# An FFN loop: PSUM emptied by four ScalarE copies, then one VectorE operation in SBUF

## The chip, the cores and the metric

The kernel runs on all 8 cores of one Trainium2 chip. Each core computes one of the 8 sequences of the batch, with its own copy of the weights; the cores don't exchange anything. The time is that of the slowest core, in microseconds (us), and a kernel's time is the median over its runs.

## The reference

Two "macaron" layers on x of shape (8, 2048, 1024). Each is half an FFN, attention, half an FFN, so there are four FFN calls and two attentions. What matters here is the FFN:

```python
def _L0_ffn_ref(x, w1, conv_w, conv_b, w2):      # x: layer-normed
    h = bit_linear(x, w1)                         # 1024 -> 4096
    h = depthwise_conv1d(h.transpose(0, 2, 1), conv_w, conv_b)   # 3 taps along the sequence
    h = h.transpose(0, 2, 1)
    h = jax.nn.silu(h)
    return bit_linear(h, w2)                      # 4096 -> 1024
```

bit_linear quantizes its input to 8 bits per token (scale 127 / max|x|) and its weight to -1, 0, 1.

## The kernel before

The work is written engine by engine as small functions, one after the other, each a block of its own on its engine; the helper class TK counts semaphores (wait, inc; `T.sw` is an engine's wait for its own last counted instruction). An engine executes its instructions in the written order, so the order of the functions in the code is the order of the work.

The program runs through: quantization of the first layer's weights, FFN f0a, attention, FFN f0b, the second layer's weights, f1a, attention, f1b. `ffn_call` (from L432 on) has a first phase, which this study is about, and a second phase. The first phase works with the hidden dimension on the partitions: the 4096 hidden units are 32 blocks of 128 (ST = 32, index c), and a tile has the 2048 tokens of the core as its columns. One pass of the loop over c, with the names and lines of the profile:

- `tA` (L625, TensorE): 32 bf16 matmuls (4 column blocks of 512 times 8 slices of the contraction) into one of two PSUM tensors, pmA for even c, pmB for odd c. Block c waits until the reader of block c - 2 has emptied its tensor (`ev_t[c - 2]`). The weights come in two halves into one SBUF tensor wslA; the second half is loaded from c = 16 on, when block 15 no longer needs the first.
- `v1` (VectorE): four scalar_tensor_tensor at L637, (PSUM + nw1) * alB, that is a correction per hidden unit and the scale per token, into the single SBUF tensor sA. Then the convolution from sA into sZ0 or sZ1: L654 (middle tap and bias), L659 (left tap), L665 (right tap; its count is `sh_t[c]`). At last L673, a running maximum acc of the squares zsq of block c - 2.
- `s2` (ScalarE): Silu in place (L683) of block c - 1, for which it waits for `sh_t[c - 1]`, and the store of it to DRAM (g_silu), a DMA on ScalarE's queue.
- `gq1` (GpSimd, L696): zsq = z * z of block c - 1 after its Silu. L719 is the same for the last block, L708 the last Silu, L729 the last two maxima.

All tensors named are float32, but the matmul operands. sA is one tensor, sZ and zsq are two each. Behind the loop L743 to L756 turn the maxima with TensorE and reduce them.

The second phase (L901, GpSimd: scale; L914 to L923, VectorE: quantize; L940, TensorE: matmuls) is not changed. It matters here only because VectorE and GpSimd work side by side in it: L901 multiplies two SBUF tensors, L917 takes two SBUF inputs. L1469, L1473 and L1632, which the rows below show, are ScalarE copies from PSUM in the two attentions.

Of the kernel before, what the change touches and what calls it, by code (L numbers as in the profile page):

```python
# [10 lines left out]
ALU = mybir.AluOpType  # L11
# [3 lines left out]
TT, ST, KC, NPAIR = S // P, DH // P, D // P, HDS // 2  # L15
# [7 lines left out]
NW1 = 144  # L23
# [47 lines left out]
def build_program():  # L71
# [28 lines left out]
    stats = nc.alloc_sbuf_tensor("stats", [P, 352], F32)  # L100
# [13 lines left out]
    blk = es.enter_context(nc.Block())  # L114
    T = TK(nc)
# [316 lines left out]
    def ffn_call(L, tag):  # L432
        snap0 = T.snap()
        with contextlib.ExitStack() as ces:
            aS = ces.enter_context(contextlib.ExitStack())
            xqT = aS.enter_context(nc.sbuf_tensor(f"xqTF{tag}", [P, KC * S], BF16))
            alB = aS.enter_context(nc.sbuf_tensor(f"alBF{tag}", [P, S], F32))
# [142 lines left out]
            with contextlib.ExitStack() as a1:  # L580
                sA = a1.enter_context(nc.sbuf_tensor(f"sA{tag}", [P, S], F32))
# [7 lines left out]
                pms = [pmA, pmB]  # L589
# [11 lines left out]
                mm_t, ev_t, base_t, sh_t, silu_t, dss_t = [], [], [], [], [], []  # L601
                gq_t, mx_t = [], []
                half_loaded = [w1_loaded, None]
                for c in range(ST):
                    if c == 16:
                        def syw1b(sy_):
                            T.wait(sy_, "sy", "te", mm_t[15])
                            for hh in range(2):
                                T.dma(sy_, "sy", "dls", out=wslA[:, hh * 8192:(hh + 1) * 8192],
                                    in_=g_wq[0][:, 16384 + hh * 8192:  # L610
                                                16384 + (hh + 1) * 8192])
                        blk.sync(syw1b)
                        half_loaded[1] = T.cnt["dls"]

                    def tA(te, c=c):
                        if c == 0:
                            T.wait_all(te, "te", snapA)
                        T.wait(te, "te", "dls", half_loaded[c // 16])
                        if c >= 2:
                            T.wait(te, "te", "ve", ev_t[c - 2])  # L620
                        pm = pms[c % 2]
                        cc = c % 16
                        for nb in range(4):
                            for k in range(KC):
                                ins = te.matmul(  # L625
                                    pm[:, nb * 512:(nb + 1) * 512],
                                    wslA[:, k * 2048 + cc * P:k * 2048 + (cc + 1) * P],
                                    xqT[:, k * S + nb * 512:k * S + (nb + 1) * 512],
                                    start=(k == 0), stop=(k == KC - 1))
                        mm_t.append(T.inc(ins, "te"))  # L630
                    blk.tensor(tA)

                    def v1(ve, c=c):
                        T.wait(ve, "ve", "te", mm_t[c])
                        for nb in range(4):
                            T.sw(ve, "ve")
                            ins = T.inc(ve.scalar_tensor_tensor(  # L637
                                sA[:, nb * 512:(nb + 1) * 512],
                                pms[c % 2][:, nb * 512:(nb + 1) * 512],
                                stats[:, NW1 + c:NW1 + c + 1],  # L640
                                alB[:, nb * 512:(nb + 1) * 512], ALU.add, ALU.mult),
                                "ve")
                        ev_t.append(ins)
                        if A1_LEVEL < 1:
                            sh_t.append(ev_t[-1])
                            return
                        z = sZ[c % 2]
                        if c >= 2 and A1_LEVEL >= 2:
                            T.wait(ve, "ve", "se", silu_t[c - 2])
                            T.wait(ve, "ve", "dss", dss_t[c - 2])  # L650
                        if c >= 2 and A1_LEVEL >= 3:
                            T.wait(ve, "ve", "ge", gq_t[c - 2])
                        T.sw(ve, "ve")
                        T.inc(ve.tensor_scalar(z[:], sA[:],  # L654
                                               convw_sb[:, 3 * c + 1:3 * c + 2],
                                               convb_sb[:, c:c + 1],
                                               ALU.mult, ALU.add), "ve")
                        T.sw(ve, "ve")
                        T.inc(ve.scalar_tensor_tensor(z[:, 1:S], sA[:, 0:S - 1],  # L659
                                                      convw_sb[:, 3 * c:3 * c + 1],  # L660
                                                      z[:, 1:S], ALU.mult, ALU.add),
                              "ve")
                        T.sw(ve, "ve")
                        sh_t.append(
                            T.inc(ve.scalar_tensor_tensor(z[:, 0:S - 1], sA[:, 1:S],  # L665
                                                          convw_sb[:, 3 * c + 2:3 * c + 3],
                                                          z[:, 0:S - 1], ALU.mult,
                                                          ALU.add), "ve"))
                        if c >= 2 and A1_LEVEL >= 3:
                            T.wait(ve, "ve", "ve", acc_init)  # L670
                            T.wait(ve, "ve", "ge", gq_t[c - 2])
                            T.sw(ve, "ve")
                            mx_t.append(T.inc(ve.tensor_tensor(  # L673
                                acc[:], acc[:], zsq[c % 2][:], ALU.max), "ve"))
                    blk.vector(v1)

                    def s2(se, cc=c - 1):
                        if A1_LEVEL < 2 or cc < 0:
                            return
                        T.wait(se, "se", "ve", sh_t[cc])  # L680
                        z = sZ[cc % 2]
                        T.sw(se, "se")
                        silu_t.append(T.inc(se.activation(z[:], z[:], AF.Silu), "se"))  # L683
                        T.sw(se, "se")
                        dss_t.append(T.dma(se, "se", "dss", out=g_silu[cc], in_=z[:]))
                    blk.scalar(s2)

                    def gq1(ge, cc=c - 1):
                        if A1_LEVEL < 3 or cc < 0:
                            return  # L690
                        if cc < 2:
                            T.wait_all(ge, "ge", ge_snapA)
                        T.wait(ge, "ge", "se", silu_t[cc])
                        if cc >= 2:
                            T.wait(ge, "ge", "ve", mx_t[cc - 2])
                        gq_t.append(T.inc(ge.tensor_tensor(  # L696
                            zsq[cc % 2][:], sZ[cc % 2][:], sZ[cc % 2][:], ALU.mult),
                            "ge"))
                    blk.gpsimd(gq1)
# [35 lines left out]
                for i in range(TT if A1_LEVEL >= 3 else 0):  # L735
                    def tmx(te, i=i):
                        if i == 0:
                            T.wait(te, "te", "ve", mx_t[ST - 1])
                            T.wait(te, "te", "ve", ev_t[ST - 1])
                        if i >= 2:  # L740
                            T.wait(te, "te", "ve", red_t[i - 2])
                        tp2_t.append(
                            T.inc(te.transpose(  # L743
                                pmA[:, (i % 2) * 512:(i % 2) * 512 + P],
                                acc[:, i * P:(i + 1) * P], ident_f[:]), "te"))
                    blk.tensor(tmx)

                    def vmx(ve, i=i):
                        T.wait(ve, "ve", "te", tp2_t[i])
                        T.sw(ve, "ve")  # L750
                        T.inc(ve.tensor_copy(
                            sA[:, 0:P],
                            pmA[:, (i % 2) * 512:(i % 2) * 512 + P]), "ve")
                        T.sw(ve, "ve")
                        red_t.append(
                            T.inc(ve.tensor_reduce(  # L756
                                stats[:, SC2 + i:SC2 + i + 1],
                                sA[:, 0:P], AX.X, ALU.max), "ve"))
                    blk.vector(vmx)
# [969 lines left out]
    if N_SUBLAYERS >= 1:  # L1729
        ffn_call(0, "f0a")  # L1730
    if N_SUBLAYERS >= 2:
        attn_l0()
    if N_SUBLAYERS >= 3:
        ffn_call(0, "f0b")
# [59 lines left out]
```

How the kernel before makes its waits and increments, by code:

```python
    def inc(self, instr, n, amount=1):  # L38
        instr.then_inc(self.sem[n], amount)
        self.cnt[n] += amount
        return self.cnt[n]
# [1 line left out]
    def wait(self, eng, ename, n, val):  # L43
        if val <= 0:
            return
        self.maxwait[n] = max(self.maxwait[n], val)
        if self.lastw.get((ename, n), -1) >= val:
            return
        eng.wait_ge(self.sem[n], val)
        self.lastw[(ename, n)] = val
```

## Time and profile before

| what | us |
|---|---|
| median of 2 runs | 11818.8 |
| the two runs | 11760.11 and 11877.48 |
| the profiled execution | 11847.28 |
| its span (slowest core, core 4) | 11845.7 |
| spans of the 8 cores | 11772.4 to 11845.7 |

The span is the time from the first to the last instruction of a core; the profiled execution took 1.6 us more. Busy shares of the span: TensorE 68%, VectorE 39%, ScalarE 20%, GpSimd 13%. They are averages over stages with different limits: the first phases of the FFN calls lie at 643 to 1085, 5375 to 5811, 6917 to 7356 and 10839 to 11276 us. In the rows PE is TensorE's matmuls, DVE VectorE, ACT ScalarE, POOL GpSimd. A row of the timeline may merge several instructions (x4); its length then runs from the first start to the last end. In brackets stands how long the engine had been idle before, and who released it.

### The profile page before, as it was taken

What the parts mean: (1) busy time and instruction counts of PE and PEld (TensorE: products, weight loads), DVE (VectorE), ACT (ScalarE), POOL (GpSimd) and SP (SyncE); (2) the same over time, 40 slices, a digit from 0 to 9 for tenths busy, and PEclk for the clock granted to TensorE, in tenths of its full rate; (3) what the DMA queues carried; (4) which work ended last, traced back from release to release, by engine and by line L of the source; (5) the groups of instructions that cost most, each with busy time, mean ns of one, the idle gap of its engine ahead of it and who ended that gap; (6) DMA issues with size and microseconds to landing.
All of it is one profiled execution on the core that took longest, in us unless ns stands there. A gap on an engine that the chain in (4) does not pass through costs nothing.

```text
span 11845.7 us, 83057 instructions; the slowest of 8 cores (11772.4 to 11845.7 us)
## 1 busy us (share of the span) xinstructions
PE 8041.1 (68%) x27412; PEld 4438.6 (37%) x27412; DVE 4648.1 (39%) x5551; ACT 2369.0 (20%) x4432; POOL 1498.2 (13%) x1017
## 2 busy tenths in 40 slices
PE   0065767776999999846572155657799999883656
PEld 0022222332777677322221022222476777531222
DVE  4587741111110110148776587750101111017966
ACT  0121022222333333012100122021333333102200
POOL 0022510000000000002252012520000000000244
PEclk9777867777555555767776577868655555586877
DMA  6312210001000000001225312210000000000232
GB/s 211 115 75 96 77 32 32 32 32 41 15 11 11 22 11 1 14 14 78 96 75 179 140 47 109 77 45 27 23 4 8 4 4 4 15 14 29 93 95 83
DMA packets 134609, 619.99 MB, mean 52 GB/s; under 512 B 17193, under 2 KB 17737, under 8 KB 102250
## 3 DMA queue, kind: packets, MB, share of 16 engines
q1 hardware_dynamic: 73258, 270.45, 7.2%
q0 software_dynamic: 36736, 159.67, 4.2%
q10 hardware_dynamic: 24192, 184.56, 3.8%
q8 instruction: 225, 3.69, 0.1%
q14 instruction: 198, 1.62, 0.1%
HBM read 403.19 MB, written 209.85 MB: 52 GB/s over the span
## 4 chain that ended last, share of the span: by engine, by line
PE 49%; DVE 26%; DMA 10%; issue 6%; ACT 5%; POOL 2%; DVEq 1%; ACTq 0%; POOLq 0%; SPq 0%
PE pmLL L1391 7%; PE psS0L L1183 6%; PE psC0L L1169 5%; PE pmW L1299 5%; PE psC2L L1169 4%; PE psS2L L1183 4%; PE psC3L L1169 4%; PE psC1L L1169 4%; DMA g_wq<-wslP 1%; PE pmL1b L1618 1%; PE pmL1a L1554 1%; ACT L1201 1%; DVE sAf1b L637 1%; DVE sAf0b L637 1%; DVE sAf0a L637 1%
## 5 line engine op out<-in xcount | busy, mean ns | idle before, releaser
L1214 DVE TENSOR_TENSOR pr00L<-pr00L,maskt 128x128 f32<-128x128 f32 x128 | 37.4, 292 | 2826.6 <-ACT pr10L L1201 2826.6
L1299 PE MATMUL pmW<-woS,ctT 128*128 128x512 f32 x1024 | 556.4, 706 | 124.3 <-DVE ctT L1284 69.5
L382 ACT ACT_TABLE_LOAD x6 | 7.7, 1283 | 3030.4 <-DMA g_wq<-wslP 1301.5
L1201 ACT ACTIVATE pr00L<-psS0L,stats 128x256 f32<-128x256 f32 x576 | 273.0, 474 | 1035.2 <-PE psS1L L1183 1033.6
L1201 ACT ACTIVATE pr01L<-psS2L,stats 128x256 f32<-128x256 f32 x576 | 273.0, 474 | 1003.6 <-PE psS3L L1183 991.8
L696 POOL TENSOR_TENSOR zsq0f1b<-sZ0f1b 128x2048 f32<-128x2048 f32 x16 | 57.6, 3601 | 3154.4 <-DVE sAf1b L637 3012.3
L683 ACT ACT_TABLE_LOAD x124 | 159.1, 1283 | 1293.3 <-DVE sZ0f0a L665 178.3
L1391 PE MATMUL pmLL<-xlnT,wp0L 128*128 128x512 f32 x768 | 399.4, 690 | 7.3 <-DMA wp0L<-wq 7.3
L1391 PE MATMUL pmLL<-xlnT,wp1L 128*128 128x512 f32 x768 | 397.8, 687 | 0.0
L696 POOL TENSOR_TENSOR zsq0f0b<-sZ0f0b 128x2048 f32<-128x2048 f32 x16 | 57.6, 3601 | 2621.4 <-DVE sAf0b L637 2479.2
L1299 PEld LDWEIGHTS pmW<-woS,ctT 128*128 128x128 f32 x1024 | 224.6, 225 | 433.7 <-issue 433.7
L1314 DVE TENSOR_TENSOR xres<-pmW,xres 128x512 f32<-128x512 f32 x64 | 44.3, 691 | 693.0 <-PE pmW L1303 689.3
L1169 PE MATMUL psC0L<-vfL,pr00L 128*128 128x65 f32 x576 | 196.3, 443 | 113.8 <-ACT pr10L L1201 94.4
L1201 ACT ACTIVATE pr10L<-psS1L,stats 128x256 f32<-128x256 f32 x576 | 269.0, 467 | 0.0
L1201 ACT ACTIVATE pr11L<-psS3L,stats 128x256 f32<-128x256 f32 x576 | 269.0, 467 | 0.0
L1391 PEld LDWEIGHTS pmLL<-xlnT,wp0L 128*128 128x128 f32 x768 | 168.6, 221 | 241.9 <-issue 241.9
L1201 ACT ACT_TABLE_LOAD x128 | 164.2, 1283 | 471.5 <-PE psS1L L1183 471.5
L1169 PEld LDWEIGHTS psC0L<-vfL,pr00L 128*128 128x128 f32 x576 | 143.9, 310 | 303.9 <-issue 303.9
L1391 PEld LDWEIGHTS pmLL<-xlnT,wp1L 128*128 128x128 f32 x768 | 168.3, 221 | 232.7 <-issue 232.7
L196 PE MATMUL ppP<-ones_f,stats 128*8 128x1 f32 x4 | 0.4, 164 | 330.5 <-DVE stats L183 330.5
L348 PE MATMUL pprP<-wslP,ones_bf 128*1 128x512 bf16 x128 | 32.4, 420 | 252.4 <-DVE wslP L333 252.4
L625 PE MATMUL pmAf0a<-xqTFf0a,wslAf0a 128*128 128x512 bf16 x512 | 144.8, 453 | 76.1 <-DVE sAf0a L637 51.3
(697 smaller groups left out, 20617.6 us busy)
## 6 DMA issues: line engine op xcount, KB each, us to landing
wbA<-w1t SPq DMA_DIRECT2D x8, 2048.0 KB
wbB<-w1t POOLq DMA_DIRECT2D x8, 2048.0 KB, 11.6
g_wq<-wslP SPq DMA_DIRECT2D x32, 512.0 KB, 2.7
g_wq<-wslP SPq DMA_DIRECT2D x8, 2048.0 KB, 6.5
g_silu<-sZ0f0a ACTq DMA_DIRECT2D x16, 1024.0 KB, 3.9
g_silu<-sZ1f0a ACTq DMA_DIRECT2D x16, 1024.0 KB, 3.9
g_silu<-sZ0f0b ACTq DMA_DIRECT2D x16, 1024.0 KB, 3.9
g_silu<-sZ1f0b ACTq DMA_DIRECT2D x16, 1024.0 KB, 3.9
```

The costliest lines, as they stand in the source:

```text
L625: ins = te.matmul(pm[:, nb * 512:(nb + 1) * 512], wslA[:, k * 2048 + cc * P:k * 2048 + (cc + 1) * P], xqT[:, k * S + nb * 512:k * S + (nb ...
L637: ins = T.inc(ve.scalar_tensor_tensor(sA[:, nb * 512:(nb + 1) * 512], pms[c % 2][:, nb * 512:(nb + 1) * 512], stats[:, NW1 + c:NW1 + c + 1 ...
L683: silu_t.append(T.inc(se.activation(z[:], z[:], AF.Silu), "se"))
L696: gq_t.append(T.inc(ge.tensor_tensor(zsq[cc % 2][:], sZ[cc % 2][:], sZ[cc % 2][:], ALU.mult), "ge"))
L1169: last = te.matmul(psC[2 * qt_local + hd][:, 0:65], pr[hd][j % 2][:, qt_local * P:(qt_local + 1) * P], vf[hd][:, j * 65:j * 65 + 65], star ...
L1183: ins = te.matmul(psS[2 * (v % 2) + hd][:, 0:256], kb[hd * DK:(hd + 1) * DK, v * P:(v + 1) * P], qb[hd * DK:(hd + 1) * DK, qc * 256:(qc + ...
L1201: T.inc(se.activation(pr[hd][v % 2][:], psS[2 * (v % 2) + hd][:, 0:256], AF.Exp, bias=stats[:, NEGM:NEGM + 1], scale=0.125), "se")
L1299: te.matmul(pm[:, nb * 512:(nb + 1) * 512], ctT[:, c * P:(c + 1) * P], woS[:, c * D + nb * 512:c * D + (nb + 1) * 512], start=(c == 0), st ...
L1314: ins = T.inc(ve.tensor_tensor(xres[:, i * D + nb * 512:i * D + (nb + 1) * 512], pmWs[i % 2][:, nb * 512:(nb + 1) * 512], xres[:, i * D + ...
L1391: ins = te.matmul(pmL[:, nb * 512:(nb + 1) * 512], wps[it % 2][:, k * P:(k + 1) * P], xlnT[:, k * S + nb * 512:k * S + (nb + 1) * 512], st ...
L1554: ins = te.matmul(pmL[:, nb * 512:(nb + 1) * 512], wcd[:, k * 512 + m * P:k * 512 + (m + 1) * P], xlnT[:, k * S + nb * 512:k * S + (nb + 1 ...
L1618: ins = te.matmul(pmL[:, nb * 512:(nb + 1) * 512], wqu[:, lk * D + p * P:lk * D + (p + 1) * P], latT[:, lk * S + nb * 512:lk * S + (nb + 1 ...
```

## The change

PSUM is emptied by ScalarE: a new function `scp1` copies the four column blocks unchanged from PSUM into sA, after block c's matmuls and after the last reader of the old sA (`sh_t[c - 1]`). TensorE now waits for this copy instead of for VectorE. VectorE waits for the copy, and does the correction and scale in place with one scalar_tensor_tensor over all 2048 columns, both tensors in SBUF. The rest of v1 stays.

```diff
-                            T.wait(te, "te", "ve", ev_t[c - 2])
+                            T.wait(te, "te", "se", ev_t[c - 2])
...
+                    def scp1(se, c=c):
+                        T.wait(se, "se", "te", mm_t[c])
+                        if c >= 1:
+                            T.wait(se, "se", "ve", sh_t[c - 1])
+                        ins = None
+                        for nb in range(4):
+                            T.sw(se, "se")
+                            ins = se.copy(sA[:, nb * 512:(nb + 1) * 512],
+                                          pms[c % 2][:, nb * 512:(nb + 1) * 512])
+                        ev_t.append(T.inc(ins, "se"))
+                    blk.scalar(scp1)
+
                     def v1(ve, c=c):
-                        T.wait(ve, "ve", "te", mm_t[c])
-                        for nb in range(4):
-                            T.sw(ve, "ve")
-                            ins = T.inc(ve.scalar_tensor_tensor(
-                                sA[:, nb * 512:(nb + 1) * 512],
-                                pms[c % 2][:, nb * 512:(nb + 1) * 512],
-                                stats[:, NW1 + c:NW1 + c + 1],
-                                alB[:, nb * 512:(nb + 1) * 512], ALU.add, ALU.mult),
-                                "ve")
-                        ev_t.append(ins)
+                        T.wait(ve, "ve", "se", ev_t[c])
+                        T.sw(ve, "ve")
+                        ins = T.inc(ve.scalar_tensor_tensor(
+                            sA[:], sA[:], stats[:, NW1 + c:NW1 + c + 1],
+                            alB[:], ALU.add, ALU.mult), "ve")
```

(The wait before the first transpose behind the loop goes from VectorE to ScalarE in the same way.)

On ScalarE, in the third pass of the first call: what stands between two Silus. pmA is read for block c = 2, sZ1 belongs to block 1; the branch ends a block of the program.

```order
-L686 UNCONDITIONAL_BRANCH
-L683 ACTIVATE sZ1f0a<-sZ1f0a 128x2048 [waits sm_ve]
+L643 UNCONDITIONAL_BRANCH
+L640 COPY sAf0a<-pmAf0a 128x512 [waits sm_te,sm_ve]
+L640 COPY sAf0a<-pmAf0a 128x512 x3
+L693 UNCONDITIONAL_BRANCH
+L690 ACTIVATE sZ1f0a<-sZ1f0a 128x2048 [waits sm_se]
 L54 DMA g_silu<-sZ1f0a 128x2048 [waits sm_se,sm_dss]
```

The wait for VectorE has moved from the Silu to the copies ahead of it. The Silu, and the store behind it, now come after the copies of the next block; the last three copies wait for nothing.

On VectorE, the pass of block 2, before:

```order
L637 SCALAR_TENSOR_TENSOR sAf0a<-pmAf0a,stats,alBFf0a 128x512 [waits sm_te,sm_ve]
L637 SCALAR_TENSOR_TENSOR sAf0a<-pmAf0a,stats,alBFf0a 128x512 [waits sm_ve] x3
L654 TENSOR_SCALAR sZ0f0a<-sAf0a,convw_sb,convb_sb 128x2048 [waits sm_se,sm_dss,sm_ge,sm_ve]
L659 SCALAR_TENSOR_TENSOR sZ0f0a<-sAf0a,convw_sb,sZ0f0a 128x2047 [waits sm_ve]
L665 SCALAR_TENSOR_TENSOR sZ0f0a<-sAf0a,convw_sb,sZ0f0a 128x2047 [waits sm_ve]
L673 TENSOR_TENSOR accf0a<-accf0a,zsq0f0a 128x2048 [waits sm_ve]
```

and the same pass now, where the lines after the change are 7 higher:

```order
L648 SCALAR_TENSOR_TENSOR sAf0a<-sAf0a,stats,alBFf0a 128x2048 [waits sm_se,sm_ve]
L661 TENSOR_SCALAR sZ0f0a<-sAf0a,convw_sb,convb_sb 128x2048 [waits sm_dss,sm_ge,sm_ve]
L666 SCALAR_TENSOR_TENSOR sZ0f0a<-sAf0a,convw_sb,sZ0f0a 128x2047 [waits sm_ve]
L672 SCALAR_TENSOR_TENSOR sZ0f0a<-sAf0a,convw_sb,sZ0f0a 128x2047 [waits sm_ve]
L680 TENSOR_TENSOR accf0a<-accf0a,zsq0f0a 128x2048 [waits sm_ve]
```

Four instructions that read PSUM have become one that reads SBUF and waits for ScalarE; nothing else moved. GpSimd and SyncE have the same instructions in the same order as before.

## Rows read from the trace of the kernel before

**Rows 1.** Busy time of the engines, sum over the four stretches of the loop

```profile
sum 1753.30, PE 1117.13 PEld 445.46 DVE 1588.10 ACT 408.77 POOL 465.58; mean PE 279.28 PEld 111.36 DVE 397.03 ACT 102.19 POOL 116.39
```

**Rows 2.** Timeline, one pass: start us, length, engine, line, [idle before]

```profile
699.99 2.35 DVE L665 SCALAR_TENSOR_TENSOR sZ1f0a<-sAf0a,convw_sb,sZ1f0a 128x2047 f32<-128x2047 f32 x1
702.45 2.29 DVE L673 TENSOR_TENSOR accf0a<-accf0a,zsq1f0a 128x2048 f32<-128x2048 f32 x1
704.85 3.31 DVE L637 SCALAR_TENSOR_TENSOR sAf0a<-pmAf0a,stats,alBFf0a 128x512 f32<-128x512 f32 x4
708.27 2.25 DVE L654 TENSOR_SCALAR sZ0f0a<-sAf0a,convw_sb,convb_sb 128x2048 f32<-128x2048 f32 x1
710.62 2.35 DVE L659 SCALAR_TENSOR_TENSOR sZ0f0a<-sAf0a,convw_sb,sZ0f0a 128x2047 f32<-128x2047 f32 x1
713.07 2.35 DVE L665 SCALAR_TENSOR_TENSOR sZ0f0a<-sAf0a,convw_sb,sZ0f0a 128x2047 f32<-128x2047 f32 x1
...
702.42 1.28 ACT L683 ACT_TABLE_LOAD   x1 [10.23 <-DVE sZ1f0a L665]
703.72 1.91 ACT L683 ACTIVATE sZ1f0a<-sZ1f0a 128x2048 f32<-128x2048 f32 x1
...
705.83 3.60 POOL L696 TENSOR_TENSOR zsq1f0a<-sZ1f0a 128x2048 f32<-128x2048 f32 x1 [9.83 <-ACT sZ1f0a L683]
...
708.31 8.75 PE L625 MATMUL pmAf0a<-xqTFf0a,wslAf0a 128*128 128x512 bf16 x32 [3.96 <-DVE sAf0a L637]
```

**Rows 3.** Waits of VectorE in the first stretch, and the timeline at c = 16

```profile
DVE sAf0a L637 <- PE pmAf0a L625: 13.1, 2, 7.4
...
857.26 9.97 PE L625 MATMUL pmAf0a<-xqTFf0a,wslAf0a 128*128 128x512 bf16 x32 [22.71 <-DMA wslAf0a<-g_wq]
...
867.40 3.31 DVE L637 SCALAR_TENSOR_TENSOR sAf0a<-pmAf0a,stats,alBFf0a 128x512 f32<-128x512 f32 x4 [5.73 <-PE pmAf0a L625]
870.83 1.34 DVE L654 TENSOR_SCALAR sZ0f0a<-sAf0a,convw_sb,convb_sb 128x2048 f32<-128x2048 f32 x1
```

**Rows 4.** Timeline, first two passes: L654 without and with GpSimd

```profile
656.57 1.35 DVE L654 TENSOR_SCALAR sZ0f0a<-sAf0a,convw_sb,convb_sb 128x2048 f32<-128x2048 f32 x1
...
666.35 4.64 DVE L654 TENSOR_SCALAR sZ1f0a<-sAf0a,convw_sb,convb_sb 128x2048 f32<-128x2048 f32 x1
...
666.30 3.60 POOL L696 TENSOR_TENSOR zsq0f0a<-sZ0f0a 128x2048 f32<-128x2048 f32 x1 [270.26 <-DVE sAf0a L637]
```

**Rows 5.** ScalarE: loads and copies elsewhere, timeline, and one line's durations

```profile
L1632 ACT COPY poutL<-pmL1b x32: 586/586/587, 8174.6 to 8361.5; 128x512 f32<-128x512 f32 x32
...
8173.29 1.28 ACT L1632 ACT_TABLE_LOAD   x1 [37.91 <-PE pmL1b L1618]
8174.59 2.60 ACT L1632 COPY poutL<-pmL1b 128x512 f32<-128x512 f32 x4
...
1830.43 0.21 ACT L1469 COPY vstg0L<-pmTrL 128x64 f32<-128x64 f32 x1
1830.54 0.22 ACT L1473 COPY vstg1L<-pmTrL 128x64 f32<-128x64 f32 x1
1830.83 1.28 ACT L1469 ACT_TABLE_LOAD   x1
```

**Rows 6.** Timeline, end of the first stretch: the last square

```profile
1076.02 2.29 DVE L729 TENSOR_TENSOR accf0a<-accf0a,zsq0f0a 128x2048 f32<-128x2048 f32 x1
1077.01 4.76 POOL L719 TENSOR_TENSOR zsq1f0a<-sZ1f0a 128x2048 f32<-128x2048 f32 x1 [9.47 <-ACT sZ1f0a L708]
```

**Rows 7.** Timeline, second FFN phase: VectorE beside GpSimd

```profile
1180.02 0.69 DVE L914 TENSOR_SCALAR r0bf0a<-Ub1f0a 128x1024 int32<-128x1024 f32 x1 [2.59 <-POOL Ub1f0a L901]
1180.82 2.10 DVE L917 SCALAR_TENSOR_TENSOR rl2f0a<-Ub1f0a,r0bf0a 128x1024 f32<-128x1024 f32 x1
...
1186.83 1.22 DVE L917 SCALAR_TENSOR_TENSOR rl0f0a<-Ub0f0a,r0bf0a 128x1024 f32<-128x1024 f32 x1
...
1180.54 3.50 POOL L901 TENSOR_TENSOR Ub0f0a<-rl0f0a,sb2f0a 128x512 f32<-128x512 f32 x2 [0.76 <-DMA rl0f0a<-g_silu]
```

More of the change, by code:

```diff
@@ L631, in ffn_call @@
                     blk.tensor(tA)
-                    def v1(ve, c=c):
-                        T.wait(ve, "ve", "te", mm_t[c])
-                        for nb in range(4):
-                            T.sw(ve, "ve")
-                            ins = T.inc(ve.scalar_tensor_tensor(
-                                sA[:, nb * 512:(nb + 1) * 512],
-                                pms[c % 2][:, nb * 512:(nb + 1) * 512],
-                                stats[:, NW1 + c:NW1 + c + 1],
-                                alB[:, nb * 512:(nb + 1) * 512], ALU.add, ALU.mult),
-                                "ve")
-                        ev_t.append(ins)
+                    def scp1(se, c=c):
[9 more added lines that the diff above has]
+                    blk.scalar(scp1)
+                    def v1(ve, c=c):
+                        T.wait(ve, "ve", "se", ev_t[c])
[3 more added lines that the diff above has]
+                            alB[:], ALU.add, ALU.mult), "ve")
                         if A1_LEVEL < 1:
-                            sh_t.append(ev_t[-1])
+                            sh_t.append(ins)
                             return
@@ L738, in tmx @@
                             T.wait(te, "te", "ve", mx_t[ST - 1])
-                            T.wait(te, "te", "ve", ev_t[ST - 1])
+                            T.wait(te, "te", "se", ev_t[ST - 1])
                         if i >= 2:
```

## The prediction

> **What bounds the kernel now.** I read the span and the stretches first, then the chain, the waits and the timeline of one stretch. The changed lines run in only four stretches, one in each FFN call, 1753 us in all of the 11845.7 of the span; VectorE is busy 90.6% of them, TensorE 63.7%, ScalarE 23.3%, GpSimd 26.6% [rows 1]. The timeline shows one pass of the loop over the 32 hidden blocks c [rows 2]. VectorE goes without a gap over about 0.1 us through four L637 (3.31 us with their gaps), L654 (2.25), L659 and L665 (2.35 each) and L673 (2.29): from one L665 to the next 713.07 - 699.99 = 13.08 us. ScalarE wakes when L665 ends (702.34), loads a table for 1.28 us, does the Silu in 1.91 us, and GpSimd squares for 3.60 us from 705.83. TensorE needs 8.75 us for a block and then waits for VectorE's last read of the PSUM buffer [rows 2]. So VectorE bounds the stretch; it waits for TensorE only at the first block and at c = 16, 5.73 us, where the second half of the weights is late [rows 3].
>
> One length in [rows 2] isn't VectorE's own. L654 takes 1.35 us where GpSimd is idle, and 4.64 us where it starts 0.05 us behind a GpSimd square of 3.60 us: it ends 1.09 us after the square [rows 4]. In the steady pass it starts at 708.27, the square ends at 709.43, and L654 ends 1.09 later. The two engines exclude each other there, at 0.90 us a pass. L637, which has one operand in PSUM, ran through the square at its normal pace (705.83 to 708.16, [rows 2]).
>
> **The change, part by part.** I count from t = 0, the end of L665 of block c - 1, in the steady pass.
>
> - ScalarE's copy. It waits for that L665, since sA is rewritten. A wait is followed by a table load: seen 0.08 us after the release, 1.30 us to the first instruction behind it, also where only copies follow [rows 5]. A 128x512 f32 copy from PSUM takes 0.586 us, and four of them with a wait before each 2.60 us [rows 5]. Here the last three have no wait. Two copies without a wait start 0.11 us apart, though each lasts 0.21 [rows 5]: an overlap of 0.10. I take 3 x 0.486 + 0.586 = 2.04 us; the upper bound is the 2.60 of the row, and below it an overlap of the whole fixed part of a copy (0.21 for 64 columns) would give 0.586 + 3 x 0.376 = 1.71. The copies end at 0.08 + 1.30 + 2.04 = 3.42. VectorE's L673 of the old block covers 2.39 of that, the rest, about 1.1 us, is a new wait of VectorE.
> - VectorE's one 128x2048 instruction in place of four. The trace has no such form with alB. L659 and L665 are the same operation over 2047 columns, both tensors in SBUF, 2.35 us [rows 2], and I take that. Bounds: 2.29 (L673) and the old 3.31. It runs from 3.52 to 5.87.
> - L654 starts at 5.98. The square can't be there yet: ScalarE's next block starts behind the copies (3.50), loads 1.30, Silu 1.91, and GpSimd starts 0.13 after it [rows 2], at 6.84. So L654 has its 1.35 us and ends at 7.33. Of itself this is the gain of 0.90.
> - The square. It arrives at 6.84, while L654 runs. In the last pass before, a square arrived at 1077.01 in the middle of VectorE's maximum (1076.02 to 1078.31) and took 4.76 us instead of 3.60: it ended 3.46 us after the maximum [rows 6]. Here it would end at 7.33 + 3.46 = 10.79. The next VectorE instruction, L659 with two SBUF inputs, is released 0.1 us after L654, when GpSimd is already waiting. The second FFN phase shows just that order: L914 to 1180.71, a GpSimd product issued at 1180.54, then L917, which has L659's kind of operands, issued at 1180.82. L917 takes 2.10 us, against 1.22 without such a neighbour at 1186.83 [rows 7]. GpSimd went first and VectorE stood until it was done. By the saving that L654 shows when it is queued (1.35 down to 1.09), the queued L659 ends 2.10 us behind the square, at 12.89, and L665 at 12.89 + 0.10 + 2.35 = 15.34.
>
> The period is 15.34 instead of 13.08, +2.26 us. In the old order the square lay under L637, which doesn't collide, and touched only 0.90 us of L654. Delaying it by the copies (3.4 us) puts it under L654 and L659. The balance: the fusion saves 3.31 - 2.35 = 0.96 and the free L654 0.90; the wait for ScalarE costs 3.52 - 2.49 = 1.03, and L659, issued at 7.43 and done at 12.89, lasts 5.46 instead of 2.35, 3.11 more. Sum 2.28, the same within the rounding of the gaps.
>
> The Trainium skill, "SBUF — State Buffer", section "Who interferes with whom", says that a VectorE instruction with two SBUF inputs contends with a GpSimd instruction that reads SBUF, that whoever comes first holds the pair of ports for its whole length, and that an instruction with at most one SBUF input, outside the doubled modes, does not contend. It speaks against moving the first operand from PSUM to SBUF. By this rule the trace agrees on all three: 4.64, 4.76 and 2.10 us on one side, L637's undisturbed 0.75 on the other.
>
> - The cover at c = 16. VectorE now loses 5.73 - 0.10 waiting there, of which L654 gives back 0.90 [rows 3]: 4.7 net. Block 15's matmuls start when block 13 is copied, at 3.42 of its pass, and take 8.8 us; the weights come 22.7 later and block 16's matmuls take 10.0 [rows 3]: it is there at 3.42 + 41.5 = 44.9. Its copy isn't released before three passes are over, at 3 x 15.34 = 46.0, so the wait goes: -4.7 per call.
> - First block. No square and no earlier L673: load and copies 3.42, +0.10, 2.35 for the fused one, against 3.31: +2.5.
> - TensorE is released by ScalarE's last copy, a little after t = 0 instead of in VectorE's middle, and has 15 us for 8.75: nothing. ScalarE has two loads, the copies and the Silu, 6.6 us of 15.3: nothing. SyncE's loads and the order on GpSimd and on both DMA queues don't move; the g_silu store sits behind the Silu, 3.4 us later in each pass, but still a pass ahead of who waits for it: nothing. The tail (last Silu, square, maxima) hangs on the last L665 as before.
>
> Per call 31 x 2.26 + 2.5 - 4.7 = 67.9 us, four calls +272. The profiled execution took 11847.3 us, so 12119. The median of the two runs shown is 28 us lower, which gives 12091; I forecast 12105, the middle. That is +2.3 to +2.4%, just beyond the 2% (236 us) that a measurement of this kernel can tell from no change.
>
> Bounds: with the copies at 2.60 (+0.56 a pass, 31 passes, four calls) +69, so 12174; at 1.71, -41, so 12064. With the fused instruction at 3.31, +119: 12224; at 2.29, -7.
>
> **Rivals.**
> - A: VectorE goes first. Its instructions follow each other within 0.1 us; if the square had to wait until VectorE pauses, it would run in the new pause, from 2.39 to 5.85, and hold the fused instruction until 5.85: the pass is 12.24 (below) + 2.08 = 14.32, +1.24, per call 38.4 + 2.5 - 2.8 (three passes are 43.0, so 1.9 of the wait at c = 16 stay) = 38.1, in all +152: 11985 on my base of 11833 (the mean of the two bases), within 2%. For it: each run of VectorE is unbroken. Against: [rows 7], where GpSimd got in through a gap of 0.11 us.
> - B: not slower. The two-input instructions don't collide with this square (a product of one tile with itself, where L901 in [rows 7] multiplies two tiles). Place: L659. Then the pass is 3.42 + 0.10 + 2.35 + 0.11 + 1.35 + 0.10 + 2.35 + 0.10 + 2.35 = 12.24 with gaps, -0.84 a pass; per call -26.0 + 2.5, and at c = 16 the wait grows to 44.9 - 36.7 = 8.2, 3.5 more: -20.0, in all -80: 11753. It decides as soon as L659 is held for less than 0.84 us. For it: nothing but that no row shows L659 beside a square. Against: [rows 6], where this very square is held by a two-input maximum.
> - C: no table load before the copies. Pass 15.34 - 1.30 = 14.04, +0.96; per call 29.8 + 1.2 - 3.2 = 27.8, in all +111: 11944, within 2%. For it: one load serves four copies at 8174.59 [rows 5], so it might serve several blocks. The Trainium skill, "ScalarE: Activation LUTs", section "Table sets: the hidden batching unit", says that cheap functions such as copy stand in every set, so that no load would be needed; it would give this case's 11944. Against: two blocks of copies in a row have a load each, though nothing but a copy lies between (1830.83, [rows 5]).
> - D: the costs are at the upper bounds (copies one by one, fused instruction nearer the old sum): about 12190.
>
> **How the numbers follow.** My forecast 0.68, A 0.09, B 0.08, C 0.05, D 0.10. The forecast's own range is 12050 to 12170; its centre is only 36 us beyond the 2% bound, and the two runs of before lie 117 us apart, so I give it 0.8 to come out beyond. Slower by over 2%: 0.68 x 0.8 + 0.10 + a little of A = 0.65. Faster by over 2%: no case gets there, 0.02. The rest, 0.33, is within 2%. The range for 8 in 10 takes in A's price and D's: 11960 to 12210.
>
> **What would show it.** In the profile of the changed kernel: L672 (the old L665) to L672 15.3 us; the copies' load 0.08 behind it and a VectorE wait for ScalarE of about 1.1 us before the fused L648; L648 at 2.35; L661 (old L654) at 1.35; the square at about 4.0 instead of 3.60; L666 (old L659) at about 5.5 instead of 2.35; L672 unchanged; no wait for TensorE at c = 16. I am wrong if L666 stays at 2.35 in the steady passes (B), if the square starts its work only in the pause before L648 and L648 is long (A), or if no load stands before the copies (C).

## The result, and the profile after

| | before | changed |
|---|---|---|
| median, us | 11830.73 (10 runs) | 12131.66 (11 runs) |
| lowest to highest | 11760.11 to 11879.12 | 12099.76 to 12224.73 |

The ratio is 1.027, with a 95% interval of 1.024 to 1.030: slower by 301 us in the medians. The forecast was 12105, in a range of 11960 to 12210.

The timeline of one pass of the changed kernel, in the first call, as in [rows 2] (columns: start in us, length, engine, line, operation; in brackets the idle time before and who ended it):

```profile
698.64 2.35 DVE L672 SCALAR_TENSOR_TENSOR sZ0f0a<-sAf0a,convw_sb,sZ0f0a 128x2047 f32<-128x2047 f32 x1
701.10 2.29 DVE L680 TENSOR_TENSOR accf0a<-accf0a,zsq0f0a 128x2048 f32<-128x2048 f32 x1
704.59 2.35 DVE L648 SCALAR_TENSOR_TENSOR sAf0a<-sAf0a,stats,alBFf0a 128x2048 f32<-128x2048 f32 x1 [1.20 <-ACT sAf0a L640]
707.05 1.35 DVE L661 TENSOR_SCALAR sZ1f0a<-sAf0a,convw_sb,convb_sb 128x2048 f32<-128x2048 f32 x1
708.50 5.50 DVE L666 SCALAR_TENSOR_TENSOR sZ1f0a<-sAf0a,convw_sb,sZ1f0a 128x2047 f32<-128x2047 f32 x1
714.10 2.35 DVE L672 SCALAR_TENSOR_TENSOR sZ1f0a<-sAf0a,convw_sb,sZ1f0a 128x2047 f32<-128x2047 f32 x1
...
701.07 1.28 ACT L640 ACT_TABLE_LOAD   x1 [8.83 <-DVE sZ0f0a L672]
702.36 2.05 ACT L640 COPY sAf0a<-pmBf0a 128x512 f32<-128x512 f32 x4
704.49 1.28 ACT L690 ACT_TABLE_LOAD   x1
705.79 1.91 ACT L690 ACTIVATE sZ0f0a<-sZ0f0a 128x2048 f32<-128x2048 f32 x1
...
707.90 3.95 POOL L703 TENSOR_TENSOR zsq0f0a<-sZ0f0a 128x2048 f32<-128x2048 f32 x1 [11.51 <-ACT sZ0f0a L690]
```

From one L672 to the next it is 714.10 - 698.64 = 15.46 us, against 13.08. Take t = 0 at L672's end, 698.64 + 2.35 = 700.99. ScalarE's load starts at 0.08, its copies end at 3.42, the fused L648 starts at 3.60 after 1.20 us of waiting and takes 2.35. L661 takes 1.35 at once, and while it runs GpSimd's square is issued (707.90). It lasts 3.95 us and ends at 711.85. L666, issued at 708.50, lasts 5.50 and ends 2.15 after the square. [rows 2] has the same operation, L659, at 2.35.

All passes from the third on have this length, but for single ones that are 0.3 to 0.4 us longer. On each core L666 is held behind a square in all 124 passes that have one; only the first block of each call has none, and there L666 takes 2.35. The view by line gives minimum, median and maximum in ns of the 16 passes that write the same tile (second call):

```profile
L661 DVE TENSOR_SCALAR sZ1f0b<-sAf0b,convw_sb,convb_sb x16: 1345/1346/1347, 5452.2 to 5916.7; 128x2048 f32<-128x2048 f32 x16
...
L666 DVE SCALAR_TENSOR_TENSOR sZ1f0b<-sAf0b,convw_sb,sZ1f0b x16: 5497/5498/5499, 5453.6 to 5918.1; 128x2047 f32<-128x2047 f32 x16
...
L703 POOL TENSOR_TENSOR zsq0f0b<-sZ0f0b x16: 3948/3949/4304, 5453.0 to 5917.5; 128x2048 f32<-128x2048 f32 x16
```

The waits of VectorE in the first call's window (total, times, longest):

```profile
DVE sAf0a L648 <- ACT sAf0a L640: 52.4, 32, 10.4
```

32 waits for the copies, the longest of 10.4 us at the first block. VectorE can't wait for TensorE itself in this loop any more; a late block of matmuls would show as a wait of the copies. The view of L625 has only four of these in the whole run, one at the first block of each call (total us, times):

```profile
  ACT L640: 63.8, 4
```

So the wait of 5.73 at c = 16 [rows 3] is gone.

The whole time also moves with the clock that TensorE is granted in the rest of the program, so I measured the loop by itself in the profiled execution of each kernel: from the start of the first L625 to the start of the last L665 (here L672), summed over the four calls, median of the eight cores. Before 1694 us (1692 to 1697 over the cores), changed 1996 us (1995 to 1997): +302 us, as much as the medians differ. The two dies of the chip (cores 0 to 3 and 4 to 7) are granted different clocks in some executions, and in the profiled one they are 121 us apart at the same 1996 us in the loop (156 and 133 us apart in those of experiments 1 and 4, where the loop is within 9 us on all cores); the ratios leave out the executions that this disturbs most.

```profile
die 0 (median of its cores): 12043.4 us, clock 0.674
die 1 (median of its cores): 12164.1 us, clock 0.664
```

### The profile page after: what moved, and what is told of

The parts are those of the page before. It is cut to its first block, busy times and chain, and to the rows that moved or that the text cites. A ratio compares the mean times of both kernels' runs of the same rounds, so it can differ in the third digit from the quotient of the medians.

```text
span 12183.9 us, 82897 instructions; the slowest of 8 cores (12033.8 to 12183.9 us)
## 1 busy us (share of the span) xinstructions
PE 8087.6 (66%) x27240; PEld 4456.1 (37%) x27412; DVE 4822.4 (40%) x5167; ACT 2796.4 (23%) x5072; POOL 1541.8 (13%) x1017
## 4 chain that ended last, share of the span: by engine, by line
PE 47%; DVE 25%; DMA 9%; ACT 9%; issue 6%; POOL 2%; DVEq 1%; ACTq 0%; POOLq 0%; SPq 0%
PE pmLL L1398 6%; PE psS0L L1190 5%; PE psC0L L1176 5%; PE pmW L1306 5%; PE psC2L L1176 4%; PE psS2L L1190 4%; PE psC3L L1176 4%; PE psC1L L1176 4%; ACT L640 1%; DMA g_wq<-wslP 1%; PE pmL1b L1625 1%; PE pmL1a L1561 1%; ACT L1208 1%; DVE sZ1f1b L666 1%; DVE sZ1f1a L666 1%
## 5 line engine op out<-in xcount | busy, mean ns | idle before, releaser
L625 PE MATMUL pmAf0b<-xqTFf0b,wslAf0b 128*128 128x512 bf16 x502 | 146.1, 459 | 98.8 <-ACT sAf0b L640 75.6
L625 PE MATMUL pmAf1b<-xqTFf1b,wslAf1b 128*128 128x512 bf16 x502 | 142.6, 450 | 100.0 <-ACT sAf1b L640 77.3
```

The source lines that it names most:

```text
L625: ins = te.matmul(pm[:, nb * 512:(nb + 1) * 512], wslA[:, k * 2048 + cc * P:k * 2048 + (cc + 1) * P], xqT[:, k * S + nb * 512:k * S + (nb ...
```

## The experiments

In all six the code outside the first phase is that of the kernel before. The ratios are against the kernel before, measured again beside the experiments on the same chip; most of their intervals are wide, so the verdicts rest on the length of a pass and on the four stretches, both read from one profiled execution of each kernel.

In the expectations, L is the prediction's own account: the square and VectorE's two-input operation hold each other up. Each rival has a letter of its own and is told where it first comes up.

| kernel | pass, us | four stretches, us | ratio to before, 95% interval |
|---|---|---|---|
| before | 13.08 | 1694 | |
| changed | 15.46 | 1996 | 1.027 (1.024 to 1.030) |
| 1: changed, square on ScalarE | 12.37 | 1623 | 0.999 (0.991 to 1.007) |
| 2: before, square on ScalarE | 12.18 | 1582 | 0.989 (0.959 to 1.020) |
| 3: before, one operation from PSUM | 13.08 | 1679 | 0.997 (0.991 to 1.004) |
| 4: before, square late | 15.32 | 1951 | 1.026 (1.002 to 1.050) |
| 5: changed, two sA | 14.30 | 1833 | 1.015 (1.009 to 1.022) |
| 6: before, 2 and 3 together | 11.21 | 1469 | 0.979 (0.971 to 0.986) |

**1. The changed kernel with GpSimd's square on ScalarE**

```diff
                     def s2(se, cc=c - 1):
...
                         dss_t.append(T.dma(se, "se", "dss", out=g_silu[cc], in_=z[:]))
...
+                        if cc >= 2:
+                            T.wait(se, "se", "ve", mx_t[cc - 2])
+                        gq_t.append(T.inc(se.activation(
+                            zsq[cc % 2][:], z[:], AF.Square), "se"))
-                    def gq1(ge, cc=c - 1):
...
```

(The waits for `gq_t` go to ScalarE's semaphore, and the square of the last block moves in the same way.)

> The changed kernel, with the square z * z taken from GpSimd and done by ScalarE right behind the Silu. The wait of VectorE for the copies stays. Theory L (the square holds L666): the pass falls from 15.46 us by the hold of 3.15 to 12.31, the held instruction is back at 2.35 us, the wait before the fused instruction stays at 1.2 us; the wait at c = 16 grows to about 8 us; per call -97.6 + 8, in all -360: about 11770. Rival W (the loss is the new hand-over from ScalarE, with its table load): the pass stays near 15.4 or grows with ScalarE's extra work, 12130 to 12150. Rival B of the prediction is out already.

Timeline of its pass, L666 is the operation that was held:

```profile
709.78 2.35 DVE L648 SCALAR_TENSOR_TENSOR sAf0a<-sAf0a,stats,alBFf0a 128x2048 f32<-128x2048 f32 x1 [1.25 <-ACT sAf0a L640]
712.24 1.35 DVE L661 TENSOR_SCALAR sZ0f0a<-sAf0a,convw_sb,convb_sb 128x2048 f32<-128x2048 f32 x1
713.69 2.35 DVE L666 SCALAR_TENSOR_TENSOR sZ0f0a<-sAf0a,convw_sb,sZ0f0a 128x2047 f32<-128x2047 f32 x1
716.15 2.35 DVE L672 SCALAR_TENSOR_TENSOR sZ0f0a<-sAf0a,convw_sb,sZ0f0a 128x2047 f32<-128x2047 f32 x1
...
722.15 2.35 DVE L648 SCALAR_TENSOR_TENSOR sAf0a<-sAf0a,stats,alBFf0a 128x2048 f32<-128x2048 f32 x1 [1.25 <-ACT sAf0a L640]
...
711.27 1.91 ACT L690 ACTIVATE sZ1f0a<-sZ1f0a 128x2048 f32<-128x2048 f32 x1
...
713.74 1.92 ACT L697 ACTIVATE zsq1f0a<-sZ1f0a 128x2048 f32<-128x2048 f32 x1 [0.56 <-DVE sZ0f0a L661]
```

L666 is back at 2.35 us, the pass is 722.15 - 709.78 = 12.37 (expected 12.31), and the stretches fell by 373 us against the changed kernel, where -360 was expected. The wait before L648 is still there, 1.25 us, and ScalarE now does 1.91 us more per pass. The wait at c = 16 came to 4.93 us, not 8, in this core's first call. With the hand-over still there and the square gone from GpSimd, the stretches are 71 us shorter than in the kernel before: the loss is gone, and theory W is out. What the hand-over itself costs is seen beside experiment 2.

**2. The kernel before with the square on ScalarE** (the same edit on the kernel before)

> The kernel before, with the square on ScalarE behind the Silu. L: L654 falls from 2.25 to 1.35 us in every pass, the pass to 12.18 us; per call 31 x -0.90 and some 2 us more at c = 16: -26, in all -100, about 11730. W: nothing of the kernel before hangs on GpSimd, 11830.

L654 in two passes in a row:

```profile
704.36 1.35 DVE L654 TENSOR_SCALAR sZ0f0a<-sAf0a,convw_sb,convb_sb 128x2048 f32<-128x2048 f32 x1
...
716.54 1.35 DVE L654 TENSOR_SCALAR sZ1f0a<-sAf0a,convw_sb,convb_sb 128x2048 f32<-128x2048 f32 x1
```

1.35 us in place of 2.25, the pass 12.18, the stretches 112 us shorter; some 100 were expected. The ratio's own interval is too wide to show it. Experiments 1 and 2 differ only in the change itself, with no square on GpSimd in either. So they give its price without the collision: 12.37 against 12.18 us a pass, 1623 against 1582, 41 us in all.

**3. One operation that reads PSUM, no copies**

```diff
-                        for nb in range(4):
-                            T.sw(ve, "ve")
-                            ins = T.inc(ve.scalar_tensor_tensor(
-                                sA[:, nb * 512:(nb + 1) * 512],
-                                pms[c % 2][:, nb * 512:(nb + 1) * 512],
-                                stats[:, NW1 + c:NW1 + c + 1],
-                                alB[:, nb * 512:(nb + 1) * 512], ALU.add, ALU.mult),
-                                "ve")
+                        T.sw(ve, "ve")
+                        ins = T.inc(ve.scalar_tensor_tensor(
+                            sA[:], pms[c % 2][:], stats[:, NW1 + c:NW1 + c + 1],
+                            alB[:], ALU.add, ALU.mult), "ve")
```

> The kernel before, with one 128x2048 scalar_tensor_tensor that reads PSUM in place of the four of 128x512; no ScalarE copies. It should take 2.35 us where the four take 3.31. L: the pass is tied to the square: L665, load, Silu, square, then the end of L654 1.09 us later; so L654 starts 0.96 us sooner, ends when it did, and lasts 3.2 us; the pass stays 13.08, the time 11830 within 20. Rival V (VectorE's own work bounds the pass): 12.12 a pass, per call some -27, in all about -107: 11725.

L636 is the one operation, L650 the old L654:

```profile
703.60 2.35 DVE L636 SCALAR_TENSOR_TENSOR sAf0a<-pmAf0a,stats,alBFf0a 128x2048 f32<-128x2048 f32 x1
706.06 3.21 DVE L650 TENSOR_SCALAR sZ0f0a<-sAf0a,convw_sb,convb_sb 128x2048 f32<-128x2048 f32 x1
...
716.68 2.35 DVE L636 SCALAR_TENSOR_TENSOR sAf0a<-pmBf0a,stats,alBFf0a 128x2048 f32<-128x2048 f32 x1
...
704.59 3.60 POOL L692 TENSOR_TENSOR zsq1f0a<-sZ1f0a 128x2048 f32<-128x2048 f32 x1 [9.48 <-ACT sZ1f0a L679]
```

The operation takes 2.35 us where four took 3.31, and the pass is still 716.68 - 703.60 = 13.08. L650 starts sooner and lasts 3.21: it ends at 709.27, 1.08 after the square (708.19). VectorE shows no idle time in such a pass, but it isn't what bounds it: the loop goes from the last tap through load, Silu and square to the end of L650. The stretches are 15 us shorter in all; the passes that are shorter lie at the start of each call, where its first two take 11.97 us. Theory V is out. The square starts 0.99 us into L636 and still takes its 3.60.

**4. The kernel before, with the square late and nothing else**

```diff
+                    def scd(se, c=c):
+                        if c < 1:
+                            return
...
+                        T.wait(se, "se", "ve", sh_t[c - 1])
+                        ins = None
+                        for nb in range(4):
+                            T.sw(se, "se")
+                            ins = se.copy(dum[:, nb * 512:(nb + 1) * 512],
+                                          alB[:, nb * 512:(nb + 1) * 512])
+                        dm_t.append(T.inc(ins, "se"))
+                    blk.scalar(scd)
```

> The kernel before, with four idle copies of alB into an unused tile on ScalarE ahead of each Silu, behind the same wait as the copies of the changed kernel; VectorE reads PSUM itself as before and waits for nothing new. So only the square is late, by about 3.5 us. L: the square arrives at 6.9 while L654 runs, L659 is held to about 5.5 us, the pass is 15.3 us, per call 68 - 5, in all +250: about 12085. W: with no new wait for VectorE the pass is 13.08 or 12.18 us: 11720 to 11840.

L652 is the old L637, L669 L654, L674 L659:

```profile
704.95 3.31 DVE L652 SCALAR_TENSOR_TENSOR sAf0a<-pmAf0a,stats,alBFf0a 128x512 f32<-128x512 f32 x4
708.37 1.35 DVE L669 TENSOR_SCALAR sZ0f0a<-sAf0a,convw_sb,convb_sb 128x2048 f32<-128x2048 f32 x1
709.82 5.50 DVE L674 SCALAR_TENSOR_TENSOR sZ0f0a<-sAf0a,convw_sb,sZ0f0a 128x2047 f32<-128x2047 f32 x1
...
720.27 3.32 DVE L652 SCALAR_TENSOR_TENSOR sAf0a<-pmBf0a,stats,alBFf0a 128x512 f32<-128x512 f32 x4
...
703.82 2.18 ACT L643 COPY dumf0a<-alBFf0a 128x512 f32<-128x512 f32 x4
...
709.48 3.69 POOL L711 TENSOR_TENSOR zsq1f0a<-sZ1f0a 128x2048 f32<-128x2048 f32 x1 [11.64 <-ACT sZ1f0a L698]
```

Without any new wait of VectorE, and with its four operations from PSUM, the pass is 15.32 us and L674 is held to 5.50, as in the changed kernel. The stretches are 257 us longer than before. That is 85% of the 302 of the change, from a delay on ScalarE whose result nobody reads. The other 45 us I put down to the hand-over less the fusion. No run takes these two apart here, but the pair of 1 and 2 gave 41 for the same.

**5. The changed kernel with two sA tiles in turn**

```diff
-                        if c >= 1:
-                            T.wait(se, "se", "ve", sh_t[c - 1])
+                        if c >= 2:
+                            T.wait(se, "se", "ve", sh_t[c - 2])
+                        sA = sAs[c % 2]
```

(sAs holds sA and a second tile sAx; VectorE's part takes the same one of the two.)

> The changed kernel with two tiles sA in turn, so that the copies of block c wait for the last reader of block c - 2, not c - 1, and are done long before VectorE asks. The wait of 1.2 us before the fused instruction goes, and the Silu isn't behind the copies any more. L: the square then arrives at 3.4 us after L672's end, in the middle of the fused instruction, which has two SBUF inputs, is held to its end (4.84) and lasts about 4.9 us; L661 is queued behind it until 9.4 and lasts 4.4; L666 is back at 2.35; the pass is 14.3 us, still 1.2 above the kernel before: the four stretches about 1850 us (before 1694, changed 1996), 11985. If one SBUF input more made no difference (M), the square would take 3.60 from 3.4, L661 would end at 8.1 and the pass would be 13.08, as in the run with one operation that reads PSUM: stretches 1690, 11830.

L652 is the fused operation in SBUF, L665 the old L654, L670 the old L659:

```profile
711.13 2.35 DVE L652 SCALAR_TENSOR_TENSOR sAf0a<-sAf0a,stats,alBFf0a 128x2048 f32<-128x2048 f32 x1
713.59 4.43 DVE L665 TENSOR_SCALAR sZ0f0a<-sAf0a,convw_sb,convb_sb 128x2048 f32<-128x2048 f32 x1
718.13 2.35 DVE L670 SCALAR_TENSOR_TENSOR sZ0f0a<-sAf0a,convw_sb,sZ0f0a 128x2047 f32<-128x2047 f32 x1
...
725.43 2.35 DVE L652 SCALAR_TENSOR_TENSOR sAxf0a<-sAxf0a,stats,alBFf0a 128x2048 f32<-128x2048 f32 x1
...
713.81 2.05 ACT L643 COPY sAxf0a<-pmBf0a 128x512 f32<-128x512 f32 x4
...
712.17 4.77 POOL L707 TENSOR_TENSOR zsq1f0a<-sZ1f0a 128x2048 f32<-128x2048 f32 x1 [9.53 <-ACT sZ1f0a L694]
```

The wait for the copies is gone and L670 is at 2.35, but the pass is 14.30, as theory L had it, still 1.22 above the kernel before. The stretches came to 1833 us where I had said about 1850; 139 above the kernel before, with no wait of VectorE in the steady passes. The square is issued 1.04 us into L652 and now lasts 4.77. Beside experiment 3 this is the plain comparison. Both squares are issued about 1 us into a 2.35 us operation with the same arithmetic. There one of the two tensors was in PSUM and the square took 3.60. Here both are in SBUF and it took 1.17 more, by which L665 ends later. One thing more differs: ScalarE's copies run beside the square here and not in experiment 3. They don't explain it. The square ends 716.94 - 713.48 = 3.46 us after the end of L652, which held it. In the changed kernel, where no copy runs beside it, it ends 711.85 - 708.40 = 3.45 us after the end of L661.

**6. The kernel before with 2 and 3 together**

> The kernel before with both: the square on ScalarE, and one 128x2048 operation that reads PSUM. L: with GpSimd out, what the one operation saves is no longer taken back: pass 12.18 - 0.96 = 11.22 us; the wait at c = 16 grows; the four stretches about 1480 us against 1694, so about 11620, 1.8% under the kernel before. Rival T: TensorE, with 8.8 us for a block and a block's start tied to VectorE's reading, becomes the bound and the pass stays at about 12.2: stretches 1580, 11720.

```profile
707.82 2.35 DVE L636 SCALAR_TENSOR_TENSOR sAf0a<-pmBf0a,stats,alBFf0a 128x2048 f32<-128x2048 f32 x1
710.27 1.34 DVE L650 TENSOR_SCALAR sZ1f0a<-sAf0a,convw_sb,convb_sb 128x2048 f32<-128x2048 f32 x1
...
719.03 2.35 DVE L636 SCALAR_TENSOR_TENSOR sAf0a<-pmAf0a,stats,alBFf0a 128x2048 f32<-128x2048 f32 x1
```

The pass is 719.03 - 707.82 = 11.21 us and the stretches 1469, 225 under the kernel before. The measured ratio of 0.979 (0.971 to 0.986), where 1.8% less was expected, puts it clearly below the kernel before and so below the changed one. In experiment 3 the fusion alone gained nothing per pass; with the square away it gains 0.97 (12.18 to 11.21), all that the one operation saves. TensorE, rival T, does not stop it.

## Why the prediction was right, and where it was off

- **The mechanism.** The forecast was that the copies delay the square, that it arrives during L654, takes the turn between two VectorE instructions 0.1 us apart, and holds L659. The profile after has each of these, and experiments 1 and 4 show it from both sides: take the square away from GpSimd and the loss is gone; delay it alone and most of the loss is there. Lengths forecast and measured: L666 5.5 and 5.50, the square 4.0 and 3.95, L661 1.35 and 1.35, L648 2.35 and 2.35, end of the copies 3.42 and 3.42.
- **The pass.** 15.34 was forecast, 15.46 measured. L648 starts 0.18 us behind the last copy (704.41 to 704.59) where I had put 0.10, and L666 is 0.04 longer than worked out. Over 124 passes these 0.12 us make 15.
- **The cover at c = 16.** This term was mis-sized. I took -4.7 us for every call from the one call that I had looked at. The view of L637 in the kernel before, what its idle time waited for (total us, times), shows that on this core only two calls had such a wait beside the 7 us of the first block:

```profile
  PE pmAf0a L625: 13.1, 2
  PE pmAf1a L625: 9.7, 2
  PE pmAf1b L625: 7.1, 1
  PE pmAf0b L625: 6.9, 1
```

The first call's is 5.7, the third's about 2.4, the others have none. So the cover was worth about 6 us over the four calls, not 19; 12 to 13 us of the shortfall. With the 15 above, 272 becomes 300; on this core the stretches grew by 299.5 (1696.1 to 1995.6), in the median of the cores by 302. The wait also differs from core to core: the traces of the eight have 2.9 to 8.9 us of it over the four calls, 8.2 on this one, so the slowest core, from which I read it, was no fair sample either.
- **What bounds the kernel.** I wrote that VectorE bounds the stretch. Experiment 3 corrects that: each pass of the kernel before is the closed chain from the last tap over load, Silu and square to L654. My own number, L654 ending 1.09 us after the square, said so. The sum for the changed kernel didn't suffer, because it followed what each step waits for and not VectorE's busy time: copies, L648, L661, the square held until L661 ends, L666 behind it, L672 (3.42 + 0.10 + 2.35 + 0.11 + 1.35 + 3.46 + 2.10 + 0.10 + 2.35 = 15.34). In the changed kernel the Silu isn't on this chain: the square is issued at 707.90 and has to wait for L661, which ends at 708.40.
- **Rivals.** A fell: the square went ahead of L666 in all 124 passes of each core, and L648 stayed at 2.35. B fell: L666 was held. C fell: 128 blocks of copies had 128 loads. By the Trainium skill, "ScalarE: Activation LUTs", section "Table sets: the hidden batching unit", copies would need none, since copy is in every set; here a block's first instruction had its load all the same. D didn't happen: the copies overlapped to 2.05 us, and the fused operation took 2.35.
- **The ports.** The Trainium skill, "SBUF — State Buffer", section "Who interferes with whom", agrees with the runs: the operation with one SBUF input left the square at 3.60 us (experiment 3), the one with two held it to 4.77 (experiment 5). But I listed the 4.64 of L654 with the two-input cases, and L654 reads only one tile, beside its constants per hidden unit. It takes turns with the square all the same (3.21 us in experiment 3, 4.43 for the same operation in experiment 5, 1.35 alone). At 1.35 us it is also much faster than the 2.35 us of a tap over 2047 of the 2048 columns, which fits the exception that this section makes for the doubled modes; no run here takes that mode away to show it.
- **The margin.** The forecast lay about 36 us beyond the 2% on its own base, little beside the 117 us between the two runs that it had; 2.7% came out, with an interval from 2.4, and about 28 of the 301 us come from the two terms above, which both erred to the low side.

## What to carry to other kernels

Before you delay an engine that feeds GpSimd, look at which VectorE instruction the GpSimd work will land beside: beside the one with an operand in PSUM it was free here, beside those with two SBUF inputs the two took turns, 3.15 us a pass, and beside the fast L654, which reads one tile, they took turns too. An engine without idle time may not be the bound if one of its instructions lasts longer than elsewhere in the same program; find what it waits for inside, since a saving ahead of it is given back (experiment 3) until that goes (experiment 6). And when a term rests on a wait seen in one call of a loop on one core, read that wait in all calls, and on the other cores, before you multiply it.

## What the runs showed of the hardware

One thing I had not expected: the hand-over from ScalarE's copies to VectorE took 0.18 us, with L648 starting at 704.59 and the copies ending at 704.41 (702.36 + 2.05). The other way round, ScalarE's load starts 0.08 us after VectorE's L672 ends. Besides, a Square behind a Silu in one block needed no second table load: 0.56 us lay between them (711.27 + 1.91 to 713.74 in experiment 1), with the store's issue in it.
